# Decoder block on one core: an earlier first batch, identity matmuls in the first steps, one root for two scales, six PSUM banks for the experts' second layer

**Trace summary.** How to read it: one execution, slowest core, us unless ns; L and a number is a source line. 1 busy time by engine, 2 the same in 40 slices (tenths; PEclk the granted TensorE clock), 3 DMA queues, 4 the chain that set the end, 5 groups by cost and what they waited for, 6 DMA issues and landing times.

```text
span 486.8 us, 20818 instructions
## 1 busy us (share of the span) xinstructions
PE 426.2 (88%) x7808; PEld 338.7 (70%) x7808; DVE 348.1 (72%) x1617; ACT 265.4 (55%) x643; POOL 286.7 (59%) x470
## 2 busy tenths in 40 slices
PE   3879999999999999999999999998754599999950
PEld 2657777777777777787777777776534477887740
DVE  6146557888888888888888888887545258778750
ACT  1236665677767776677766777666523144334500
POOL 4223446567776777757777677765555026666753
PEclk9999999999999999999999999999965799999995
DMA  4600000001110111101011000000003323333100
GB/s 147 232 13 14 25 13 14 26 27 34 32 31 25 32 29 30 32 25 36 26 32 30 25 26 16 20 20 15 12 29 101 105 63 114 97 103 119 44 17 19
DMA packets 25719, 22.50 MB, mean 46 GB/s; under 512 B 3606, under 2 KB 21072, under 8 KB 25620
## 3 DMA queue, kind: packets, MB, share of 16 engines
q1 hardware_dynamic: 23284, 16.96, 11.8%
q0 software_dynamic: 2336, 4.20, 2.7%
HBM read 12.13 MB, written 9.58 MB: 45 GB/s over the span
## 4 chain that ended last, share of the span: by engine, by line
PE 65%; ACT 16%; issue 9%; DVE 3%; POOL 3%; DMA 2%; POOLq 0%; SPq 0%; ACTq 0%; DVEq 0%
PE banks L576 24%; PE banks L632 13%; PE banks L805 8%; PE banks L584 7%; ACT arena L830 6%; ACT arena L921 6%; PE banks L569 4%; ACT arena L829 4%; PE banks L781 3%; PE banks L644 2%; DMA expert_in<-x,sidx 1%; PE banks L729 1%; PE banks L802 1%; DMA v_bias<-in_L_attn_qkv_b 1%; DMA EB<-expert_in 1%
## 5 line engine op out<-in xcount | busy, mean ns | idle before, releaser
L1048 DVE TENSOR_REDUCE mx<-banks 128x8 f32<-128x1024 f32 x64 | 78.0, 1220 | 26.3 <-PE banks L584 26.2
L829 ACT ACTIVATE arena<-banks,first_half 128x512 f32<-128x512 f32 x64 | 44.1, 689 | 56.6 <-PE banks L584 56.6
L632 PE MATMUL banks<-arena,V 128*32 128x128 f32 x2048 | 71.7, 282 | 0.0
L440 POOL TENSOR_TENSOR rs<-ve,minus_half 128x1 f32<-128x1 f32 x32 | 18.1, 565 | 90.4 <-DVE ve L1024 90.4
L859 ACT ACTIVATE arena<-banks 128x1024 f32<-128x1024 f32 x64 | 62.0, 1021 | 16.4 <-PE banks L584 16.4
L921 ACT ACTIVATE arena<-banks,b1T 128x321 f32<-128x321 f32 x64 | 33.8, 529 | 55.5 <-PE banks L781 54.9
L632 PEld LDWEIGHTS banks<-arena,V 128*32 128x32 f32 x2048 | 53.8, 112 | 9.6 <-issue 5.8
L512 POOL DMA_INDIRECT out_x<-ot,idx x40 | 40.4, 1011 | 24.5 <-DVE ot L1241 15.8
L576 PE MATMUL banks<-QE,kT 32*128 32x128 f32 x1024 | 39.5, 292 | 5.0 <-DVE kT L963 1.6
L576 PEld LDWEIGHTS banks<-QE,kT 32*128 32x128 f32 x1024 | 34.0, 194 | 12.7 <-issue 10.8
L576 PE MATMUL banks<-x1T,CE 32*128 32x128 f32 x1024 | 38.5, 287 | 4.5 <-ACT arena L830 0.6
(11 more groups left out here) (171 smaller groups left out, 1037.4 us busy)
## 6 DMA issues: line engine op xcount, KB each, us to landing
w_sb<-in_L_ffn_W SPq DMA_DIRECT2D x16, 256.0 KB, 3.1
expert_in<-zeros SPq DMA_DIRECT2D x10, 266.5 KB, 3.3
EB<-expert_in SPq DMA_DIRECT2D x8, 325.0 KB, 4.2
X<-in_x SPq DMA_DIRECT2D x32, 64.0 KB, 2.0
C<-in_ctx SPq DMA_DIRECT2D x32, 64.0 KB, 2.7
out_x<-fb SPq DMA_DIRECT2D x32, 64.0 KB
out_x<-ot,idx POOLq DMA_INDIRECT x40, 2.2
b2b<-in_L_ffn_b SPq DMA_DIRECT2D x1, 512.0 KB
```

Source lines behind the costliest of these rows:

```text
L632: mm = pe.matmul(bank(name)[VW * s:VW * (s + 1), half * P:(half + 1) * P], V[:, h, :], scored[:, h // NA, h % NA, :], start=q == 0, stop=q ...
L829: nc.scalar.activation(to[:, :, :, 0:W2C], at_bank[:, :, :, 0:W2C], ACT.Relu, scale=first_half[:])
L1048: v.tensor_reduce(mx[b % 2][:, 8 * half:8 * half + 8].rearrange("p (j a) -> p j a", a=NA), pair("s2", half).rearrange("p j (a t) -> p j a ...
```

**Old kernel.**

| what | value |
|---|---|
| median of 3 runs | 484.56 us (483.58 to 487.75) |
| profiled execution | 488.51 us, span 486.8 us |
| PE busy | 426.2 us, 88% of the span |
| DVE / POOL / ACT busy | 348.1 (72%) / 286.7 (59%) / 265.4 us (55%) |
| mean granted PE clock | 0.954 |
| chain of waits | PE 65%, ACT 16%, issue 9%, DVE 3%, POOL 3%, DMA 2% |

**Task.**

```python
q = relu(q) + FEATURE_EPS; k = relu(k) + FEATURE_EPS          # linear attention
num = einsum('bhld,bhlde->bhle', q, cumsum(einsum('bhld,bhle->bhlde', k, v), axis=2))
den = maximum(einsum('bhld,bhld->bhl', q, cumsum(k, axis=2))[..., None], DEN_EPS)
x = layernorm(x + (num / den) @ out_w.T + out_b)
...
attn = softmax(where(dist > 64, -inf, qh @ kh.T * scale))     # kh = vh = heads of ctx
x = layernorm(x + (attn @ vh) @ W_proj.T + b_proj)
...
top1 = argmax(softmax(xf @ wg)); rank = position of the token within its expert
buf[top1 * capacity + rank] = xf                              # if rank < capacity
y = gelu(eb @ W1 + b1) @ W2 + b2                              # per expert, F = 512
x = layernorm(x + where(valid, y[slot], 0) * gate)
```

**Patch.**

- Loads: the first batch and the QK bias come ahead of the V bias, which gets a semaphore of its own; only the first use of V waits for it. The output projections and b1 are transposed in step 0, behind the first QKV, and VectorE copies them out (with two further constants) after the first V.
- Clearing: V2 is cleared by ACT from a zero tile, V1 by VectorE; POOL waits for V2 alone.
- PE runs 6 identity matmuls before the first weights, 2 after the x transpose of steps 0 and 1, 4 after the first QKV, 2 ahead of step 1's t1 and 5 in step 2. They write PSUM bank 7, which nobody reads then.
- One POOL root of two columns gives the second norm's scale and the root from which VectorE makes the fallback scale; three small POOL operations per batch go away, VectorE gets two.
- The second layer of the experts writes six banks, four of which it shares with the first layer; the waits follow. The claims of banks by the jobs are now recorded as they are issued.

```diff
+        y_bank = max_bank + act_bank
...
             sp.dma_start(w_rows[:, 0:3, :], qkv_w.rearrange("(k p) d -> p k d", p=P)).then_inc(qkv_in, 16)
+            sp.dma_start(qk_rows[:], qkv_b[0:2 * D].rearrange("(k p) -> k p", p=P)).then_inc(qkv_in, 16)
             load(0)
-            sp.dma_start(qk_rows[:], qkv_b[0:2 * D].rearrange("(k p) -> k p", p=P)).then_inc(qkv_in, 16)
-            sp.dma_start(v_bias[:], qkv_b[2 * D:3 * D].unsqueeze(0).broadcast_to([P, D])).then_inc(qkv_in, 16)
+            sp.dma_start(v_bias[:], qkv_b[2 * D:3 * D].unsqueeze(0).broadcast_to([P, D])).then_inc(v_bias_in, 16)
...
-                g.tensor_tensor(rs2[:], ve2[:], minus_half[:, 0:1], ALU.pow).then_inc(rstd2_ready, 1)
+                g.tensor_tensor(rs2[:], ve2[:], minus_half[:, 0:2], ALU.pow).then_inc(rstd2_ready, 1)
...
-            def op_fbs(b):
-                pool.wait_ge(rstd2_ready, b + 1)
-                own.mark(g.tensor_scalar(fbv[:], mv2[:, 1:2], rs2[:], rs2[:], ALU.mult, ALU.mult))
-                own.wait()
-                own.mark(g.tensor_scalar(fbe[:], fbv[:], LN_EPS, None, ALU.add))
-                own.wait()
-                wait(pool, fb_ready, b - 3)
-                g.tensor_tensor(fbs[b % 4][:], fbe[:], minus_half[:, 0:1], ALU.pow).then_inc(fbs_ready, 1)
...
             pe.wait_ge(ident_ready, 1)
-            pe.wait_ge(qkv_in, 48)
+            def busy(count):
+
+                for _ in range(count):
+                    pe.matmul(banks[:, 7, 0:P], ident[:], ident[:], start=True, stop=True)
+
+            busy(6)
+            pe.wait_ge(qkv_in, 32)
             for k in range(3):
-                pe.transpose(banks[:, 0, k * P:(k + 1) * P], w_rows[:, k, :], ident[:])
-            pe.transpose(banks[:, 1, 0:2], qk_rows[:], ident[0:2, 0:2]).then_inc(setup_full, 1)
-            pe.wait_ge(weights_in, 48)
-            for k in range(2):
-                pe.transpose(banks[:, 2, k * P:(k + 1) * P], w_rows[:, 3 + k, :], ident[:])
-            pe.transpose(banks[:, 2, 2 * P:2 * P + E * FC], b1_rows[:], ident[0:E * FC, 0:E * FC]).then_inc(wo_full, 1)
-            pe.wait_ge(setup_done, 1)
-            pe.wait_ge(wo_done, 1)
+                pe.transpose(banks[:, 2, k * P:(k + 1) * P], w_rows[:, k, :], ident[:])
+            pe.transpose(banks[:, 2, 3 * P:3 * P + 2], qk_rows[:], ident[0:2, 0:2]).then_inc(setup_full, 1)
+
+            def turn_other_weights():
+                pe.wait_ge(weights_in, 48)
+                for k in range(2):
+                    pe.transpose(banks[:, 1, k * P:(k + 1) * P], w_rows[:, 3 + k, :], ident[:])
+                pe.transpose(banks[:, 1, 2 * P:2 * P + E * FC], b1_rows[:], ident[0:E * FC, 0:E * FC]).then_inc(wo_full, 1)
+
+            last_on = {}
 
             def claim(name, b):
 
-                here = [k for k, job in enumerate(JOBS) if job[0] == name][0]
-                for at_bank, used in enumerate(BANKS[name]):
-                    n, k = b + JOBS[here][1], here
-                    while n >= 0:
-                        k -= 1
-                        if k < 0:
-                            n, k = n - 1, len(JOBS) - 1
-                        before, lag, theirs = JOBS[k]
-                        if used in theirs and 0 <= n - lag < B:
-                            pe.wait_ge(COPIED[before][theirs.index(used)], n - lag + 1)
-                            break
+                for used, copied in zip(BANKS[name], COPIED[name]):
+                    if used in last_on:
+                        pe.wait_ge(*last_on[used])
+                    last_on[used] = (copied, b + 1)
...
             for n in range(B + LAST):
+                if n == 1:
+                    pe.wait_ge(wo_done, 1)
                 at(op_y1T, n - 2)
                 at(op_lg, n - 8)
                 at(op_xT, n)
+                if n < 2:
+                    busy(2)
+                if n == 0:
+                    pe.wait_ge(setup_done, 1)
                 at(op_o2, n - 6)
                 at(op_o1, n - 2)
                 at(op_t2, n - 4)
                 at(op_qkv, n)
+                if n == 0:
+                    turn_other_weights()
+                    busy(4)
                 at(op_mxT, n - 3)
                 at(op_cT, n - 2)
                 at(op_s2t, n - 3)
                 at(op_rk, n - 8)
+                if n == 2:
+                    busy(5)
                 at(op_x1T, n - 2)
                 at(op_pv1, n - 1)
                 at(op_s2, n - 2)
                 at(op_y2T, n - 5)
+                if n == 1:
+                    busy(2)
                 at(op_t1, n - 1)
...
+                        if e > 0 and j < 2 * FC * e + 4:
+                            pe.wait_ge(y_done, (e - 1) * JT + 3 + j % 4)
...
-                    i = e * JT + k
-                    if i >= 2:
-                        pe.wait_ge(y_done, i - 1)
+                    if e > 0 and k < 2:
+                        pe.wait_ge(y_done, (e - 1) * JT + k + 1)
                     for f in range(FC):
                         if k == 0:
-                            mm = pe.matmul(max_bank[i % 2][VW * f:VW * (f + 1), 0:D], hT[e % 2][:, f, ROWS - VW:ROWS],
+                            mm = pe.matmul(y_bank[k][VW * f:VW * (f + 1), 0:D], hT[e % 2][:, f, ROWS - VW:ROWS],
                                            w2_sb[e % 2][:, f, :], start=True, stop=True, tile_position=(0, VW * f))
                         else:
-                            mm = pe.matmul(max_bank[i % 2][:, 0:D], hT[e % 2][:, f, (k - 1) * P:k * P],
+                            mm = pe.matmul(y_bank[k][:, 0:D], hT[e % 2][:, f, (k - 1) * P:k * P],
                                            w2_sb[e % 2][:, f, :], start=(f == 0), stop=(f == FC - 1))
                     mm.then_inc(y_full, 1)
                     if e == E - 1 and k == 2:
+                        pe.wait_ge(y_done, e * JT + 1)
...
+            act.wait_ge(zeros_ready, 2)
+            for tile in V2:
+                last = nc.scalar.copy(tile[:].rearrange("p h w -> p (h w)"), zeros[:, 0:H * VW])
+            last.then_inc(V2_cleared, 1)
+            act.wait_ge(V2_cleared, 1)
+            for tile in V2:
+                for q in range(2):
+                    last = nc.scalar.copy(tile[:, q:H:2, SLOT * q + HD], ones[:, 0:H // 2])
+            last.then_inc(V2_cleared, 1)
...
-            for tile in V1 + V2 + mxs + carry:
+            v.memset(zeros[:], 0.0).then_inc(zeros_ready, 1)
+            v.memset(ones[:], 1.0).then_inc(zeros_ready, 1)
+            for tile in V1 + mxs + carry:
                 last = v.memset(tile[:], 0.0)
             own.mark(last)
+            v.memset(first_half[:], 0.0).then_inc(cleared, 1)
             own.wait()
-            for tile in V1 + V2:
+            for tile in V1:
                 for q in range(2):
                     v.memset(tile[:, q:H:2, SLOT * q + HD:SLOT * q + HD + 1], 1.0)
-            v.memset(first_half[:], 0.0).then_inc(cleared, 1)
             dve.wait_ge(cleared, 1)
             v.memset(first_half[0:W2C, :], 1.0).then_inc(cleared, 1)
             dve.wait_ge(ident_ready, 1)
@@ -941,21 +958,25 @@
             own.wait()
             own.mark(v.tensor_reduce(head_mask[:], lane[:].rearrange("p (a d) -> p a d", d=HD), AX_X, ALU.add))
             own.mark(v.tensor_tensor(lane_pair[:], lane[:, 0:NA], lane[:, NA:2 * NA], ALU.add))
+            dve.wait_ge(setup_full, 1)
+            v.tensor_copy(wqkvT[:], banks[:, 2, 0:3 * D])
+            v.tensor_scalar(qk_bias[:], banks[:, 2, 3 * P:3 * P + 2], FEATURE_EPS, None, ALU.add).then_inc(setup_done, 1)
+            dve.wait_ge(setup_done, 1)
             own.wait()
-            own.mark(v.memset(odd_part[:], 0.0))
-            own.wait()
-            v.tensor_copy(odd_part[:].rearrange("p a b -> p (a b)")[:, 0:E * E:E + 1], lane[:, VW - 1:VW].broadcast_to([P, E]))
-            v.tensor_scalar(minus_head[:], lane_pair[:].unsqueeze(2).broadcast_to([P, NA, P]), -1.0, None, ALU.mult)
-            v.memset(zeros[:], 0.0).then_inc(zeros_ready, 1)
-            dve.wait_ge(setup_full, 1)
-            v.tensor_copy(wqkvT[:], banks[:, 0, 0:3 * D])
-            v.tensor_scalar(qk_bias[:], banks[:, 1, 0:2], FEATURE_EPS, None, ALU.add).then_inc(setup_done, 1)
-            dve.wait_ge(wo_full, 1)
-            v.tensor_copy(woT[:], banks[:, 2, 0:D])
-            v.tensor_copy(wpT[:], banks[:, 2, D:2 * D])
-            v.tensor_copy(b1T[:], banks[:, 2, 2 * D:2 * D + E * FC]).then_inc(wo_done, 1)
-            dve.wait_ge(wo_done, 1)
-            dve.wait_ge(consts, CONSTS)
+
+            def other_constants():
+                dve.wait_ge(wo_full, 1)
+                v.tensor_copy(woT[:], banks[:, 1, 0:D])
+                v.tensor_copy(wpT[:], banks[:, 1, D:2 * D])
+                v.tensor_copy(b1T[:], banks[:, 1, 2 * D:2 * D + E * FC])
+                v.tensor_scalar(minus_head[:], lane_pair[:].unsqueeze(2).broadcast_to([P, NA, P]), -1.0, None,
+                                ALU.mult).then_inc(wo_done, 1)
```

(55 more changed lines are left out.)

**Effect.** Change in run time: -2.2%.

| | before | after |
|---|---|---|
| median of 10 runs | 484.25 us (481.58 to 487.75) | 473.9 us (472.64 to 476.61) |
| ratio, 95% interval | 1 | 0.9783 [0.9752, 0.9814] |
| profiled execution, span | 488.51 us, 486.8 us | 475.41 us, 473.7 us |
| PE busy | 426.2 us, 88% | 424.0 us, 90% |
| DVE / POOL busy | 348.1 / 286.7 us | 351.7 / 258.3 us |

What follows compares the result with a forecast made beforehand. The prediction took TensorE to set the pace. From 484.6 us it subtracted 2.5 for the start, 3.5 for the faster pace and 2 for the drain, giving 476.6; it predicted 476.5 us, range 471.0 to 481.5.

Steps and rivals of the forecast that it cites:

- the earlier first batch: At the start: loading the first batch ahead of the late bias and other weights was to save 2.5 us.
- the faster pace of PE in the first steps: In the first steps: identity matmuls bring TensorE's faster pace at around 10 to 14 us, not about 31; 3.5 us saved.
- the drain: Between attention steps and experts: VectorE's residual no longer waits on three POOL operations (about 1.2 us per batch); 2 us saved.
- the six banks: In the expert stage: TensorE is busy 19.86 of 20 us, so six second-layer banks remove no wait; 0 us.
- the two terms of the start: At the start: 2.5 us for the new load order and 3.5 us for TensorE's earlier faster pace.
- the copies between: First steps: as roughly 12 us of cold matmul time shrinks towards 7, copies (QE, CE, x1) take over as limits.
- VectorE's two extra operations: In each step: two small operations fit VectorE's slack; the opposing case had them delay 32 steps by 0.1 us (3 us).

**Why the prediction was right, and where its terms were too small.**

The forecast was 476.5 us (471.0 to 481.5), as 484.6 less 2.5 for the earlier first batch, 3.5 for the faster pace of PE in the first steps, 2 for the drain and 0 for the six banks. Measured were 473.9 us against 484.25: 10.35 us (9.0 to 12.0 by the interval of the ratio) instead of 8, inside the range. The mechanisms were as forecast; the two terms of the start were too small.

**Main cause.** The kernel gains most of its time in the first 30 us, by two things of about equal size: work starts earlier, and PE works at its faster pace from about 7 us instead of about 32. The landmark is the first score product of the second attention sublayer (x1T times CE) for the first batch, which starts at 28.65 us instead of 38.26: 9.61 us earlier. Taken apart on the chip: with the identity matmuls alone in the old kernel it starts at 32.78 us and the kernel takes 481.56 us beside 486.69 for before in that session; with the new setup order alone it starts at 32.28 us and the kernel takes 479.56 beside 484.62; with everything of the change but the identity matmuls it starts at 33.84 us and the kernel takes 478.83 beside the same 486.69. In the four profiles with both, it starts at 28.23 to 28.68 us.

**The setup order: 2.5 us forecast, 3.4 to 4.0 measured.** The mechanism was right. The first weight transpose no longer waits for the V bias (it starts at 3.56 us instead of 6.00 where no identity matmuls stand ahead of it), and the other weights no longer stand ahead of the first batch. The first scores start at 9.42 us against 12.91 in the kernel before (3.5 us) and 12.81 in the old kernel with identity matmuls (3.4 us), and at 8.99 and 8.90 in the two kernels with the new order and no identity matmuls (3.9 and 4.0 us). At the landmark the order is worth 4.1 us with identity matmuls (32.78 less 28.65) and 4.4 to 6.0 without (38.26 less 33.84 and 32.28); what goes beyond the earlier start is matmuls that ran slow in the one kernel and fast in the other. In time it is worth 5.0 us, 481.56 less 476.57, with identity matmuls and POOL's fallback scale on both sides. How much of it comes from the loads, the other weights or the clearing of V2 was not run apart.

**The faster pace: 3.5 us forecast, 3.6 to 5.6 measured.** This was the most undersized term. Forecast was a rise at 10 to 14 us; it came at about 7.3 us, seen in the QKV matmuls, whose pairs take 0.77, 0.55 and 0.39 us one after the other where the kernel before takes 0.77, 0.64 and 0.63. Forecast was also that 5 us of slow matmul time would go and that the copies between would take 1.5 of them back as the new limit. From the first scores to the landmark PE was busy 20.82 us before and 13.76 in the change with only the 12 identity matmuls that come ahead of the first scores, with the same work otherwise: 7.1 us went, and the idle time grew from 4.5 to 5.5 us, so only 1.0 came back as waiting. It sits at x1, one of the copies that the prediction named: the wait ahead of its first transpose is 1.99 us where it was 1.29, while the one for VectorE's maximum is 1.27 where it was 1.33. Of the 6.1 us that are left, the two kernels with the new order and no identity matmuls have 0.5 and 2.0, since their pace also rises earlier than before. The identity matmuls are worth 5.48 us at the landmark in the old order and between 3.6 (32.28 less 28.68) and 5.6 us (33.84 less 28.23) in the new one. In time, the change without them took 478.83 us and the change with those 12 took 474.16, on the same chip: 4.7 us. The 9 later ones thus add nothing to the time that these runs show.

The page TensorE: Matmul & The Clock Gate of the Trainium skill, in the section Part 1: The HAM clock gate (the "warmup" mystery), says that "the default state is throttled, and activity releases the throttle". The traces agree: every kernel here starts with slow matmuls. The same section of the Trainium skill says that the moment of the change varies, by about half a microsecond between runs of back-to-back matmuls. Here, with gaps between the matmuls, it varied by more: with the same work on PE the pace rose near 16 us in one profile and near 21 in another, and the second batch's 32 score matmuls took 1.17 us in the one and 2.09 in the other.

**The drain: 2 us forecast, 2.0 to 2.4 measured.** The step was that VectorE's residual in the last batches waits for POOL's fallback scale, and it held. From the last batch's x1T,CE product to the last scatter it takes 24.09 us, and with the scale put back on POOL 26.05; over all eight profiles it is 23.03 to 24.09 us in the four with the shared root and 25.55 to 26.17 in the four without (means 23.56 and 25.93). The spread of 1 us within the four with the shared root goes with the granted clock of the stretch, 0.60 in the two longer ones and 0.72 in the two shorter. With the scale put back the kernel took 476.57 us, 2.4 more than the 474.16 of the change with 12 identity matmuls in that session, and the residual waited for POOL twice, 1.55 and 1.13 us, where it now waits 0.46 us for PE. Batches followed each other 0.67 us faster, not by the whole 1.2 us of POOL's three operations, because another chain then sets the step. In the chain of waits the 3.82 us from one residual (347.95) to the next (351.77) run through VectorE's gating, PE's transposes, ACT's copy of them and PE's logits and projection; POOL's root and x2 are not in it. That VectorE's two extra operations would sit in its slack held as well: 308.44 us with them and 308.40 without from the first batch's x1T,CE product to the last's.

**Six banks: 0 forecast, 0 measured.** With two banks put back the kernel took 474.06 us, and the experts' stage took 93.56 us against 93.60. PE has no idle time there for a bank, so more banks have nothing to remove.

**Why 10.35 and not 13.1.** The two profiled executions are 13.1 us apart, because that of before was 4.3 us above its median and that of after 1.5. Part of it has a place in the trace: in the profile of before PE fell to the slow pace at 339 us, late in the last full steps, and there the stretch from the first batch's x1T,CE product to the last's is 310.36 us against 308.44, 1.9 us more. The windows (PEclk is the third figure from the end) and the score matmuls there:

```profile
337.00:339.00 2.00, 1.20 (x7) 0.83 (x7) 1.41 (x7) 0.10 (x1) 0.00 (x0) 1.00 0.00 0
339.00:342.00 3.00, 2.84 (x49) 2.39 (x49) 1.91 (x14) 1.59 (x7) 2.00 (x4) 0.53 0.01 3
```

```profile
339.57 2.09 PE L576 MATMUL banks<-x1T,CE 32*128 32x128 f32 x32
```

A granted clock of 0.53, nearly all of it the lower level of 1.2 GHz, goes with 2.09 us per 32 score matmuls, and 1.00 (2.4 GHz) with 1.17. PE had been busy 1.20 of the 2 us ahead of it. The three profiles without identity matmuls have this fall ahead of the last batch's product, all three 301 us after the landmark (339, 335 and 334 us). The five with them pass that place at full clock, with the same jobs on PE. Nothing in these runs says how matmuls in the first 20 us could bear on it; that stays open, and so does how much of the timed gain it is. Without it, the landmark (9.61 us) and the drain (1.85) already give 11.5 us, inside the interval.

**What to carry to other kernels.**

Read the duration of one recurring matmul group over the first tens of microseconds: if it is near twice that of the full steps, PE is still at its slow pace. Identity matmuls into a free bank, in the time in which PE waits for its first load and up to the first scores, were here worth as much as a better load order, and 12 did what 21 do. To tell such parts from each other, compare where a fixed instruction starts in each trace, not the spans. More buffers help only where the trace has a wait for one, and work taken off an engine shows in the time only where that engine is waited for: of the 28 us that POOL no longer works, about 2 us arrived, all of it in the drain.

**What the runs showed of the hardware that I had not expected.**

**The granted clock of the profile is 1.00 while matmuls run slow at the start.** In all windows of before up to 60 us it reads 1.00, although 32 score matmuls take 2.09 us at 12.91 and 21.06 us, as they do at 339.57 us with a granted clock of 0.53:

```profile
10.00:15.00 5.00, 3.38 (x42) 2.90 (x45) 0.81 (x3) 0.00 (x0) 1.69 (x3) 1.00 0.98 359
15.00:20.00 5.00, 4.47 (x49) 3.05 (x47) 1.10 (x4) 2.24 (x4) 1.45 (x3) 1.00 1.01 312
```

A fall that comes after a first rise does show: with the new order and no identity matmuls, the window from 24 to 28 us reads 0.57. Before the first rise the durations have to be read, not the clock.

**The stretch from the last scatter to the second layer of expert 0 varies by 4.2 us with nothing changed in it:** 14.68 to 18.92 us over the eight profiles. Two parts can be seen. The last scatter's landing takes from 4.10 to 6.60 us in the chains of waits, and the 16 first-layer matmuls take from 4.59 to 7.29 us, depending on how many of them run at the slow pace after the wait for the rows. The kernel with 12 identity matmuls had the short form of both, and with it the shortest span (467.8 us); the windows of the two, first the kernel with 12, then the change (PEclk 1.00 in the one, 0.50 and 0.90 in the other):

```profile
365.00:370.00 5.00, 2.21 (x11) 1.64 (x12) 2.46 (x10) 0.45 (x1) 0.00 (x0) 1.00 0.57 192
370.00:375.00 5.00, 4.93 (x32) 3.48 (x31) 1.81 (x9) 3.78 (x8) 0.00 (x0) 1.00 0.00 0
```

```profile
370.00:375.00 5.00, 3.38 (x10) 2.36 (x11) 2.96 (x14) 0.38 (x1) 0.00 (x0) 0.50 0.44 135
375.00:380.00 5.00, 4.93 (x27) 3.27 (x25) 0.57 (x2) 3.85 (x8) 0.00 (x0) 0.90 0.00 0
```

This is as large as a single part of the change, so one span says little of any of them; the starts of fixed instructions say more.

**A root on POOL costs little more for a second column.** The power of a 128x1 tile takes 566 ns in the mean (the kernel before) and that of a 128x2 tile 724 ns (the change), so two roots in one instruction save 408 ns against two instructions.
